# Sixteen self attention units of half 1 moved among the steps of half 0 between self and cross attention

**Profile.** The page is one execution under the profiler, slowest core; times in us unless marked ns, Lnnn a source line. Parts: engine busy times, 40 slices in busy tenths (PEclk is TensorE's granted clock), DMA queues, the critical chain, the costliest instruction groups (busy, mean ns, idle before and its releaser), DMA issues.

```text
span 978.7 us, 16239 instructions
## 1 busy us (share of the span) xinstructions
PE 891.8 (91%) x6305; PEld 226.3 (23%) x6305; DVE 611.1 (62%) x1046; ACT 841.9 (86%) x978; POOL 83.2 (9%) x100
## 2 busy tenths in 40 slices
PE   7888978999999999999999999999999999999704
PEld 3433431111111222211121121121211121211302
DVE  6665872222224100229999944999991899999597
ACT  4556529999999999999999999999999999999230
POOL 4645540000000000000000000000000000000000
PEclk8999979999999999999999999999999999999857
DMA  4653311100110000031101110011110110110000
GB/s 105 167 132 107 80 48 31 31 25 25 27 36 21 26 1 2 25 66 34 38 19 30 37 35 25 19 31 37 30 29 25 38 31 20 38 33 1 0 0 22
DMA packets 53787, 37.39 MB, mean 38 GB/s; under 512 B 10428, under 2 KB 52480, under 8 KB 53696
## 3 DMA queue, kind: packets, MB, share of 16 engines
q1 hardware_dynamic: 51000, 31.21, 12.1%
q0 software_dynamic: 1632, 4.92, 1.9%
q10 hardware_dynamic: 1072, 0.15, 0.1%
HBM read 28.31 MB, written 7.87 MB: 37 GB/s over the span
## 4 chain that ended last, share of the span: by engine, by line
ACT 54%; PE 20%; issue 18%; DVE 7%; DMA 0%; POOL 0%; DVEq 0%; ACTq 0%
ACT PR L845 50%; PE ps L1521 5%; PE ps L1734 2%; ACT PR L843 2%; PE ps L1498 2%; PE ps L1478 1%; PE ps L1501 1%; DVE col L1246 1%; PE ps L1396 1%; PE ps L1405 1%; DVE ps L1049 1%; PE ps L1358 1%; ACT PR L801 1%; DVE XN L902 1%; DVE PR L1267 1%
## 5 line engine op out<-in xcount | busy, mean ns | idle before, releaser
L845 ACT ACTIVATE PR<-ps 128x1024 f32<-128x1024 f32 x760 | 698.7, 1255 | 2.4 <-PE ps L1734 2.2
L1521 PE MATMUL ps<-PR,VC 128*18 128x512 f32 x3040 | 400.3, 598 | 0.9 <-ACT PR L845 0.8
L1734 PE MATMUL ps<-QQ,KX 50*128 50x512 bf16 x1520 | 275.8, 384 | 16.7 <-ACT PR L845 4.4
L1734 PEld LDWEIGHTS ps<-QQ,KX 50*128 50x128 bf16 x1520 | 69.3, 93 | 396.0 <-ACT PR L845 368.9
L1049 DVE CUSTOM_DVE_ANT_0 ps<-ps,cmask 128x512 f32<-128x512 f32 (+3 forms) x128 | 60.7, 512 | 73.4 <-PE ps L1478 73.3
L1051 DVE TENSOR_REDUCE mx<-ps 128x1 f32<-128x512 f32 x64 | 42.6, 687 | 72.9 <-PE ps L1478 72.8
L1521 PEld LDWEIGHTS ps<-PR,VC 128*18 128x18 f32 x3040 | 51.0, 96 | 114.2 <-issue 97.4
L1167 DVE TENSOR_SCALAR KS<-ps 128x512 int32<-128x512 f32 x56 | 38.3, 685 | 35.4 <-PE ps L1751 35.4
L1478 PE MATMUL ps<-KS,QQ 48*128 48x512 bf16 (+1 forms) x192 | 49.1, 339 | 6.6 <-DVE mx L1049 2.5
L843 ACT ACTIVATE PR<-ps 128x1024 f32<-128x1024 f32 (+3 forms) x64 | 49.9, 973 | 4.5 <-PE ps L1501 4.5
L1167 DVE TENSOR_SCALAR C<-ps 128x512 int32<-128x512 f32 x56 | 38.3, 684 | 22.6 <-PE ps L1751 22.6
(11 more groups left out here) (197 smaller groups left out, 821.1 us busy)
## 6 DMA issues: line engine op xcount, KB each, us to landing
KX<-ctx_k_parts SPq DMA_DIRECT2D x128, 72.0 KB
KX<-ctx_k_parts SPq DMA_DIRECT2D x128, 48.0 KB
ctx_k_parts<-cpart POOLq DMA_DIRECT2D x24, 192.0 KB, 3.1
C<-in_ctx SPq DMA_DIRECT2D x12, 256.0 KB, 3.0
KX<-ctx_k_parts SPq DMA_DIRECT2D x128, 24.0 KB
q_parts<-part SPq DMA_DIRECT2D x4, 384.0 KB, 2.8
QQ<-q_parts SPq DMA_DIRECT2D x24, 64.0 KB
self_k_parts<-kpart SPq DMA_DIRECT2D x4, 192.0 KB, 3.3
```

What stands on the lines that cost most here:

```text
L845: act.activation(PR[:, at, :, :], ps[:, b:b + 2, :], ACT.Exp, bias=BIAS0, scale=NATURAL).then_inc(s["x_exp"], 1)
L1521: last = mm(ps[32 * c:32 * c + 18, bank, lo:HALF], window, rows[c // 2][:, c % 2, lo:HALF], start=start and e == 0, stop=bool(stop and e = ...
L1734: last = mm(ps[:, b + a, :], KX[head_rows(a), j % 3, 2 * e + k, at:at + P], QQ[head_rows(a), qb, 4 * hb + 2 * e + k, :], start=True, stop= ...
```

**Timings so far.**

- median of 3 runs: 982.73 us (980.77 to 984.78)
- the profiled execution: 980.57 us, span 978.7 us
- ScalarE (ACT) busy: 841.9 us, 86% of the span
- TensorE (PE) busy: 891.8 us, 91%
- VectorE (DVE) busy: 611.1 us, 62%
- chain that ended last, by engine: ACT 54%, PE 20%, issue 18%, DVE 7%

**Reference program.**

```python
def attn(x):                       # x: (1, 1024, 128), after layernorm
    Q = ((x @ W_dq) @ W_uq).reshape(1, 1024, 16, 8)
    K = ((x @ W_dkv) @ W_uk).reshape(1, 1024, 16, 8)
    V = ((x @ W_dkv) @ W_uv).reshape(1, 1024, 16, 8)
    scores = einsum('bqhd,bkhd->bhqk', Q, K) / sqrt(8)
    a = softmax(where(causal, scores, -inf))
    return einsum('bhqk,bkhd->bqhd', a, V).reshape(1, 1024, 128) @ W_o

x = x + attn(layernorm(x))
x = x + xattn(layernorm(x), ctx_1024)     # 16 heads of 8, 6404 keys, softmax over keys
x = x + ffn(layernorm(x))                 # quantised activations and weights, 128 -> 384 -> 128
```

**Modification.** The first of the four sets of half 1's self attention (16 units, 8 product groups) leaves the passes, where 24 of 32 groups stay, and goes into the early loop at its steps 60 to 75, one unit a step; the loop has 78 steps for 73. These units' scores lie in banks 2 and 3. From the fourth set on the maxima run on two banks (0 and 1) for three, half 0's steps after the first on bank 4 alone, and spreading the queries uses two banks (5 and 6) for three. The moved products gather in bank 7, are copied out by VectorE after the loop, and the rest of the same heads is added to them later. The shift rows of this set are loaded ahead of the first context keys.

```diff
-PRE, PRE_UNITS = 4, 32
-SLOTS, HALF_GAP = 73, 4
+PRE, PRE_UNITS, HALF_0_UNITS, SECOND_AT = 4, 48, 32, 60
+SLOTS, HALF_GAP = 78, 4
...
-SELF_FIRST, SELF_GROUPS = 2 * KT, 32
+SELF_FIRST, SELF_GROUPS = 2 * KT, 24
...
         def accumulator(g):
-                return 1 + 2 * (g - SELF_FIRST) // SELF_GROUPS
+                return 1 if g - SELF_FIRST < PER_SET // 2 else 2
...
         def unit_behind(d):
-            return d - LEAD
+            if 0 <= d - LEAD < HALF_0_UNITS:
+                return d - LEAD
+            second = HALF_0_UNITS + d - SECOND_AT
+            return second if HALF_0_UNITS <= second < PRE_UNITS else None
+        def products_before(d):
+            u = d - LEAD if d - LEAD < HALF_0_UNITS + 2 else HALF_0_UNITS + d - SECOND_AT
+            first, last = (1, HALF_0_UNITS // 2) if d - LEAD < HALF_0_UNITS + 2 else (HALF_0_UNITS // 2 + 1, PRE_UNITS // 2)
+            return u // 2 - 1 if u % 2 and first <= u // 2 <= last else None
+        def unit_banks(u):
+            return 3 if u < HALF_0_UNITS else 2
...
+        TWO_FROM = RING_PLACE[("block", 3 * PER_SET, 0)]
         def ring_bank(*event):
-            return RING_PLACE[event] % 3 if RING_PLACE[event] < len(EARLY) else 7
+            at = RING_PLACE[event]
+            if at >= len(EARLY):
+                return 7
+            return at % 3 if at < TWO_FROM else (at - TWO_FROM) % 2
...
-            return 4 if name in ("back1", "project", "query", "flag") else 3
+            return 3 if name == "back0" else 4
...
+            shift_rows(2)
-            shift_rows(2)
...
-                act.activation(PR[:, u % 8, :, lo:HALF], ps[:, 3:5, lo:HALF], ACT.Exp).then_inc(s["self_exp"], 1)
+                act.activation(PR[:, u % 8, :, lo:HALF], ps[:, unit_banks(u):unit_banks(u) + 2, lo:HALF], ACT.Exp).then_inc(s["self_exp"], 1)
...
-                if 0 <= unit_behind(d) < PRE_UNITS:
+                if unit_behind(d) is not None:
-                act.activation(QQ[:, 0, p, :], ps[:, 5 + p % 3, :], ACT.Copy).then_inc(s["queries_copied"], 1)
+                act.activation(QQ[:, 0, p, :], ps[:, 5 + p % 2, :], ACT.Copy).then_inc(s["queries_copied"], 1)
...
             def set_out(n):
-                dve.tensor_copy(OT[:, n, halves[0]], ps[:, 7, :]).then_inc(s["self_out"], 1)
+                dve.tensor_copy(OT[:, n % 2, halves[n // 2]], ps[:, 7, :]).then_inc(s["self_out"], 1)
...
             def pass_out(a):
-                if a in (1, 2):
-                    dve.tensor_copy(OT[:, a - 1, halves[1]], ps[:, 6 + a % 2, :]).then_inc(s["self_out"], 1)
+                if a == 1:
+                    dve.tensor_tensor(OT[:, 0, halves[1]], OT[:, 0, halves[1]], ps[:, 7, :], ALU.add).then_inc(s["self_out"], 1)
+                elif a == 2:
+                    dve.tensor_copy(OT[:, 1, halves[1]], ps[:, 6, :]).then_inc(s["self_out"], 1)
+            set_out(2)
...
-                elif at < len(EARLY):
+                elif at < TWO_FROM:
+                elif TWO_FROM < at < len(EARLY):
+                    pe.wait_ge(s["m_reduced"], at - 1)
+                if at == len(EARLY):
+                    pe.wait_ge(s["self_out"], 3)
...
-                unit_scores(u // 2, u, 3).then_inc(s["self_ready"], 1)
-            def four_heads(v, half, e, rows, lo, bank, start=False, stop=False):
+                if u == HALF_0_UNITS:
+                    pe.wait_ge(s["m_reduced"], TWO_FROM)
+                unit_scores(u // 2, u, unit_banks(u)).then_inc(s["self_ready"], 1)
+            def four_heads(v, half, e, rows, lo, bank, start=False, stop=False, last_e=1):
-                              start=start and e == 0, stop=bool(stop and e == 1))
+                              start=start and e == 0, stop=bool(stop and e == last_e))
             def self_products(g):
-                if g == 8:
-                    pe.wait_ge(s["self_out"], 1)
+                if g in (8, 16):
+                    pe.wait_ge(s["self_out"], g // 8)
-                           kt == 0, kt == 4 * qb + 3).then_inc(s["self_pv"], 1)
+                           kt == 0, kt == 4 * qb + 3, 1 - qb).then_inc(s["self_pv"], 1)
             def back(k, h, a):
-                    pe.wait_ge(s["self_exp"], PRE_UNITS)
+                    pe.wait_ge(s["self_exp"], HALF_0_UNITS)
-                    pe.wait_ge(s["self_out"], 4)
+                    pe.wait_ge(s["self_out"], 5)
...
-                u = unit_behind(d)
-                if 0 <= u < PRE_UNITS:
-                    self_scores(u)
-                if u % 2 and 1 <= u // 2 <= PRE_UNITS // 2:
-                    self_products(u // 2 - 1)
+                if unit_behind(d) is not None:
+                    self_scores(unit_behind(d))
+                if products_before(d) is not None:
+                    self_products(products_before(d))
...
-                if p == 3:
-                    pe.wait_ge(s["queries_copied"], SPREAD_PAIRS + 1)
+                if p >= 2:
+                    pe.wait_ge(s["queries_copied"], SPREAD_PAIRS + p - 1)
-                    last = mm(ps[:, 5 + p % 3, :], spread[1][:, m, p, :], part[:, m, halves[0]], start=m == 0, stop=m == 2)
+                    last = mm(ps[:, 5 + p % 2, :], spread[1][:, m, p, :], part[:, m, halves[0]], start=m == 0, stop=m == 2)
+            pe.wait_ge(s["self_exp"], PRE_UNITS)
...
             def clear(a):
-                    pe.wait_ge(*((s["w_t_copied"], 3), (s["x_out"], 1), (s["self_out"], 3), (s["flag_ready"], 2), (s["x_out"], 2))[a - 1])
+                    pe.wait_ge(*((s["w_t_copied"], 3), (s["x_out"], 1), (s["self_out"], 4), (s["flag_ready"], 2), (s["x_out"], 2))[a - 1])
```

**Forecast.** ScalarE's exponentials were taken to set the pace from about 150 to 900 us. From 982.7 us, 13.6 us leave the passes and 7.5 us are added to the early part: 976.6 us, range 972 to 983 us.

**After the run.** Run time went up by 0.55%.

| | before | changed |
|---|---|---|
| median of 11 runs each | 984.78 us | 990.98 us |
| the profiled execution, its span | 980.57 us, 978.7 us | 988.71 us, 986.9 us |

The ratio is 1.0055, with a 95% interval of 1.0032 to 1.0078: slower by about 5 us, where 976.6 us had been forecast.

The account below looks back on a forecast made before the run.

Parts of the forecast that it names:

- the forecast's 7.5 us: Early part, ahead of the passes: predicted net growth of about 7.5 us, with the loop ending 10 us later.
- What leaves the passes: ScalarE's exponential passes: 16 units at 0.85 us each come off the path that sets the end, 13.6 us.
- The units bring 15 us of work to TensorE: Early loop: the set asks 15 us of TensorE, some 5 don't fit, waits add another 5; loop ends 10 us later.
- mostly idle there: Early loop, where the units are put back: ScalarE mostly idle, and so is TensorE, at half clock.
- the sum's 6 us of idle time: TensorE between 125 and 145 us: 6 us idle, and about 10 us if the clock stays full.
- 1.3 us at least: Moved units on two shared banks: scores wait for the exponential before, 0.49 + 0.78 = 1.3 us a unit at least.
- A full clock gives back half of the 4.34 us of spreading the queries: Spreading and cross queries: about half of 4.34 us and of a 2.02 us matmul come back, part counted already.
- the spreading loses a bank: Spreading of the queries: it has one bank fewer; no size was given.
- The way to the other side: Early loop: TensorE's clock stays at half, early part grows some 20 us, about 989 us; slower by over 0.5%: 0.12.

**Why the prediction was wrong.**

The forecast was 982.7 - 13.6 + 7.5 = 976.6 us, a gain of 6 us. Measured was a ratio of 1.0055 in the timing of record (984.78 to 990.98 us) and 1.0011 in another; the two traces, piece by piece, account for +1.9 us. Of the 8.0 us between that and the forecast's gain of 6.1 us, with the forecast's 7.5 us taken as 9.7 us of loop less 2.2 us of spreading, about 3.4 us lie in the spreading and the pause behind it, 2.2 us in the loop, 1.9 us in the passes and 0.5 us in the tail.

**Main cause.** Sixteen units taken out of ScalarE's passes shorten these by 11.7 us (754.0 to 742.3 us from the first to the last of their exponentials), but put into the early loop they make it and the spreading of the queries behind it 13.1 us longer (32.1 to 45.2 us from the third set's negated maxima to the first cross exponential). Two waits that the change brings make the difference between gain and loss: all sixteen units share one pair of banks, so that the scores of one wait for the exponential of the one before, and spreading the queries has two banks for three, so that its matmuls wait for copies; a pause of TensorE follows it. With the last seven units on two pairs of banks and the spreading on four banks, the same change took 980.94 us, 0.9936 of the kernel before, about the gain that had been forecast, where the change itself, timed beside it, stood at 1.0011.

Point by point:

- *What leaves the passes, 13.6 us at 0.85 us a unit.* Right: 0.85 us a unit after the change too, and with the spreading on four banks the passes were 13.4 us shorter. In the changed kernel 11.7 us arrived, where TensorE started the passes at half clock behind its pause (granted clock 0.50 from 170 to 174 us) and ScalarE had to wait for scores.
- *The units bring 15 us of work to TensorE, part of it fits into idle time, and each waits for the exponential before it: the loop ends 10 us later.* Nearly right, 11.9 us, though TensorE was not mostly idle there as the prediction says: it was busy for 14.0 of the 20 us, and only the sum's 6 us of idle time were right. The mechanism held: the last seven units came 1.4 us apart on average, where 1.3 us at least had been forecast; with the units left out, that part of the loop was 8.5 us shorter, although at a lower clock, while the banks alone, with no unit moved, made it 2.5 us longer. With the last seven units on two pairs of banks it was 3.1 us shorter than in the change, and their exponentials left the chain of work that ended last.
- *A full clock gives back half of the 4.34 us of spreading the queries, so that the early part grows by only 7.5 us.* This is the step that failed; the early part grew by 13.1 us. The clock did stay full and the matmuls of the spreading took 2.8 us, but TensorE then paused 3.60 us ahead of the first cross scores, for 1.00 us before, so spreading and pause together were 1.2 us longer instead of about 2 us shorter. That the spreading loses a bank was named in the prediction, but given no price. With the spreading on four banks the pause was 1.04 us and that stretch 4.9 us for 7.66.
- *The way to the other side, that the clock stays at half in the loop.* It was not that in the trace of record (granted 1.00 from 123 to 160 us). In a second trace of the change the clock was lower in the loop (0.85), and that part took 41.2 us for 37.55: a price of this kind exists, at a few us.

The pause lies where TensorE reads a flag, branches on it past a path that is not taken, and goes on with the passes. In the changed kernel the only thing that moves in the pause is one packet of 16 KB of instructions, and in seven of eight traces, at either clock, the first cross scores follow that packet by 2.5 to 3.0 us. With the spreading on two banks the packet started at 164.85 us, behind the spreading's matmuls; on four banks, with no wait for a copy ahead of the flag, it started at 162.48 us, while they still ran, and the first scores came 2.8 us earlier. The Trainium skill, "Runtime: NRT & Kernel Launch", section "Instruction fetch mechanics", says that a taken branch whose target isn't held yet waits for its instructions to be loaded; the traces with the long pause agree, by that one packet in the 3.60 us. That the loading causes the pause is an inference, as no run moved the branch alone. The kernel before with the banks of the change, which spreads on two banks too, fits in: its packet came 4.2 us ahead of the first scores, before the first query was copied, and it had no pause (0.04 us). Why the packet came so early there stays open.

How much slower the change is also stays open within the two intervals: 1.0011 and 1.0055 are of the same two kernels, and the 1.9 us of the traces, 1.002, lie within the first and below the second. The one trace of the kernel before is also shorter than any timed run of it (980.57 us, for 980.77 us at the least), so a part of the 11.9 us of the loop can be chance. That the change is no gain, and that the two waits cost it one, doesn't hang on that.

**What to carry to other kernels.**

Work moved from a full engine into another's gaps pays only what is left after the new waits: price the handover (scores, exponential, scores again on the same banks: 1.7 us for the widest units here, 1.0 us of it the exponential) and not the busy time alone, and give it a second buffer where one is free. When a serial stretch is compressed, look at what stands in its shadow. Here that was a branch with, by the traces, the loading of instructions behind it: some 2.5 to 3.0 us from the packet to the first scores, whatever the matmuls ahead of it took. A full clock for those matmuls did not shorten it, and half clock did not hide it (with the sixteen units left out the matmuls took 5.25 us and the pause was still 2.53 us). What helped was to take away the waits ahead of the branch, so that TensorE came to it earlier: the pause fell from 3.60 to 1.04 us. Where the first part of the traces differs by several us, compare stretches between the same events before explaining a difference of spans.

**What was not expected of the hardware.**

The first 53 to 59 us vary by 6 us from trace to trace with the same instructions on TensorE. The copy of the first negated maxima starts at 53.0 us in the kernel before, at 59.0 and 55.2 us in two traces of the change, at 53.0 us in the change with two pairs of banks, and at 59.0 us in the kernel before with the banks alone; so it doesn't follow the change. It goes with the granted clock: from 30 to 39 us this was 1.00 in the two traces with 53.0 us, 0.67 in the one with 55.2 us and 0.50 in the two with 59.0 us. What sets it there stays open. The 6 us are 0.6% of the span, as much as the effect looked for.

The Trainium skill, "TensorE: Matmul & The Clock Gate", Part 1, says that the number of matmuls at the lower clock at a kernel's start differs between runs of the same kernel, at a cost under 1% of a usual span. The traces differ at the start too (0.83 over the first 20 us in the kernel before, 0.91 in the changed one), but it is the quicker start that goes with the later copy: the 6 us come from the stretch behind it.
